# Moving the adjacency's high part and the transposed x to the end of SBUF in a graph layer with a routed feed-forward layer

## The chip, the cores and the metric

The kernel runs on one core of one Trainium2 chip. Its time is the device time of one launch in microseconds (us); three executions of the kernel before gave 429.51, 429.66 and 430.4 us, median 429.66. A profiled execution is a fourth one, with its own time.

## What is computed

The input is x, 16 samples of 512 rows of 256 float32 values, and adj, a 512 x 512 integer matrix.

```python
def gnn(x, adj, W, b):                    # W: 256 x 512, halves Wi and Wj
    mi = jnp.einsum('bkd,od->bko', x, Wi)
    mj = jnp.einsum('bkd,od->bko', x, Wj)
    deg = adj.sum(axis=1)
    return deg[None, :, None] * (mi + b) + jnp.einsum('ij,bjo->bio', a, mj)

def ffn(x, W1, b1, W2, b2, Wg, bg):       # 8 experts, 256 -> 512 -> 256
    idx = argmax(x @ Wg + bg)             # one expert for each row
    return relu(x @ W1[idx] + b1[idx]) @ W2[idx] + b2[idx]

x = x + gnn(layernorm(x), adj, gnn_W, gnn_b)
x = x + ffn(layernorm(x), W1, b1, W2, b2, Wg, bg)
```

## The kernel before, in words

Each float32 matrix is split into a high part (rounded to the type float32r) and a low part (the rest, in the same type). A product is the sum of three products of parts: high by high, high by low, low by high. So each logical matmul is three of TensorE's. In each of them one operand is stationary (loaded by LDWEIGHTS, 128 columns) and the other is moving. In the rows of the profile `out<-a,b` of a matmul names the moving operand a and the stationary one b.

**The graph stage** goes over 16 samples (line 545). For each of four blocks of 128 rows of a sample:

- `proj_j` and `proj_i` (line 497) multiply x by the weights. Stationary are slices of x's transposed parts `xt_hi` and `xt_lo`, moving are `gw_h` and `gw_l` (264 columns for j, 272 for i). That is 6 matmuls each.
- `agg` (lines 514 and 518) multiplies the adjacency by mj of the sample before. Stationary is `adj_h`, moving are `mj_h` and `mj_l` (264 columns): 8 matmuls, and one ahead of them with `deg_w` stationary. The entries of adj are small whole numbers, so `adj_l` is not used here (line 645).

ScalarE reads the products out of PSUM (668, 677, 679), VectorE makes the low parts (819, 823) and adds the aggregate (829), GpSimd adds mi (1196), computes the inverse deviations (1179, 1188) and scatters the finished rows by expert into DRAM (1204). The layer norm and the gating run a sample or two behind.

**The expert stage** takes each expert's rows in tiles of 256. The first three tiles are of expert 0 and written out (559 to 574), the rest run in loops over the experts (619). There are 36 tiles, 19 of even experts and 17 of odd ones. For a tile:

- `first_layer` (line 592): 24 matmuls, the expert's W1 parts stationary, the transposed rows `zt_h` and `zt_l` moving (256 columns).
- `transpose_rows` (line 582): 4 transposes of the next tile's rows `zn`.
- `second_layer` (line 603): 24 matmuls, the hidden parts `hh` and `hl_` stationary, the W2 parts moving (256 columns).

An expert's weights lie in a pair of buffers, high and low, W1 and W2 one behind the other. Even experts use `ew_h0` and `ew_l0`. Odd experts use the memory of `xt_hi` and `xt_lo`, which the graph stage has done with by then. In the profile an odd expert's weights so have the names xt_hi and xt_lo. Everything is ordered by semaphores; the order of instructions on each engine is written out in the program.

**Where the buffers lie.** Every buffer takes the same range in all 128 partitions. The allocator hands them out one behind the other in the order of the calls of `sb`, so a buffer's place follows from the sizes ahead of it. In KB from the start of a partition, added up from that list (each start rounded up to 32 bytes):

| buffer | KB before | KB after | size |
|---|---|---|---|
| adj_h | 5.4 | 180.2 | 8 |
| gw_h, gw_l | 33.5 to 42 | 25.5 to 34 | 4.25 each |
| xt_hi (odd experts, high) | 91.2 | 188.2 | 8 |
| xt_lo (odd experts, low) | 99.2 | 196.2 | 8 |
| mj_h, mj_l | 107 to 124 | 83 to 100 | 4.1 each, two of each |
| x1 | 132 to 149 | 108 to 125 | 4.2 each, four |
| rt | 149.8 | 125.8 | 16.3 |
| zn, zt_h, zt_l | 166.1, 168.1, 170.1 | 142.1, 144.1, 146.1 | 2 each |
| hr, hh, hl_ | 172.1, 176.1, 180.1 | 148.1, 152.1, 156.1 | 4 each |
| ew_h0 (even experts, high) | 188.2 | 164.2 | 8 |
| ew_l0 (even experts, low) | 196.2 | 172.2 | 8 |

Of the kernel before, what the change touches and what calls it, by code (L numbers as in the profile page):

```python
# [6 lines left out]
F32R = mybir.dt.float32r  # L7
# [7 lines left out]
P = 128  # L15
# [9 lines left out]
def moe_gnn_kernel(nc, x, x_t, adj_t, gnn_w, gnn_b, gnn_b_cols, w1, b1_cols, w2, b2, wg_cols, bg, out):  # L25


    B, S, D = x.shape
    E, _, H = w1.shape
    T = B * S  # L30
    NT = S // P
    KD = D // P
# [8 lines left out]
    W1N, W2N = KD * H, KH * D  # L41
# [9 lines left out]
    with ExitStack() as ctx:  # L51
        def sb(name, shape, dt=F32):
            return ctx.enter_context(nc.sbuf_tensor(name, shape, dt))
# [42 lines left out]
        filling = sb("filling", [P, TH, ROW])  # L96


        adj_h = sb("adj_h", [P, NT, S], F32R)
        adj_l = sb("adj_l", [P, NT, S], F32R)  # L100
        deg_row = sb("deg_row", [32, S])
        deg_w = sb("deg_w", [P, S], F32R)
# [36 lines left out]

        xin = [sb(f"xin{i}", [P, NT, GX]) for i in range(XINS)]  # L140
        xt = [sb(f"xt{i}", [P, KD, S]) for i in range(2)]
        xt_hi = sb("xt_hi", [P, 2, KD * S], F32R)
        xt_lo = sb("xt_lo", [P, 2, KD * S], F32R)
        xt_h = [xt_hi[:, i, :].rearrange("p (k s) -> p k s", k=KD) for i in range(2)]
        xt_l = [xt_lo[:, i, :].rearrange("p (k s) -> p k s", k=KD) for i in range(2)]
        mj_h = [sb(f"mj_h{i}", [P, NT, GX], F32R) for i in range(2)]
        mj_l = [sb(f"mj_l{i}", [P, NT, GX], F32R) for i in range(2)]
        mi = [sb(f"mi{i}", [P, NT, GX]) for i in range(2)]
# [26 lines left out]
        y = sb("y", [P, TH, D])  # L175
        tok_early = sb("tok_early", [P, TH], I32)
        tok = sb("tok", [P, TH], I32)
        ew_h = [sb("ew_h0", [P, W1N + W2N], F32R)[:], xt_hi[:].rearrange("p i n -> p (i n)")]
        ew_l = [sb("ew_l0", [P, W1N + W2N], F32R)[:], xt_lo[:].rearrange("p i n -> p (i n)")]
        w1_h = [w[:, 0:W1N].rearrange("p (k n) -> p k n", k=KD) for w in ew_h]  # L180
        w1_l = [w[:, 0:W1N].rearrange("p (k n) -> p k n", k=KD) for w in ew_l]
        w2_h = [w[:, W1N:].rearrange("p (k n) -> p k n", k=KH) for w in ew_h]
# [1110 lines left out]
```

## Time and profile before

| | |
|---|---|
| median of the runs shown | 429.66 us |
| the profiled execution, its own time | 428.65 us |
| its span, first to last instruction | 426.9 us |
| TensorE matmul busy | 410.0 us, 96% |
| TensorE weight load busy | 400.4 us, 94% |
| VectorE, ScalarE, GpSimd busy | 323.4, 253.5, 289.8 us |
| mean granted TensorE clock | 0.987 of full speed |

PE is TensorE's matmul side, PEld its weight loads, DVE VectorE, ACT ScalarE, POOL GpSimd. Matmuls are pipelined: a matmul's own duration (some 280 ns) is more than twice the distance from one matmul's start to the next one's, and it is this distance that makes up the time.

### The profile page before, as it was taken

The page shows a single profiled execution, that of the slowest core. Times are in us where ns is not written, and L with a number is a line of the kernel's source. Part 1 is how long each engine was busy: PE and PEld are TensorE (multiplying, and loading weights), DVE is VectorE, ACT ScalarE, POOL GpSimd, SP SyncE. Part 2 cuts the span into 40 slices and gives each one's busy share as a digit, 9 for nine tenths or more (in the row PEclk, how much of TensorE's full clock was granted, in tenths as well). Part 3 has the DMA queues.
Part 4 walks back from the last instruction along what each step waited for, and adds up shares of the span by engine and source line. Part 5 has one row for each costly group of instructions (what it writes and reads, how often), then busy time and mean ns, then how long its engine had stood idle before and what let it go on. Part 6 is the DMA issues. An engine that isn't in the chain of part 4 may idle for free.

```text
span 426.9 us, 11721 instructions
## 1 busy us (share of the span) xinstructions
PE 410.0 (96%) x3386; PEld 400.4 (94%) x3386; DVE 323.4 (76%) x869; ACT 253.5 (59%) x606; POOL 289.8 (68%) x315
## 2 busy tenths in 40 slices
PE   9899999999999999989989999999999999999990
PEld 5699999999999999988989999999999999999990
DVE  4859988888888888877868776677677877786560
ACT  5854444444445555346476877677667766776660
POOL 5266788888888888877446666666666657666562
PEclk9999999999999999999999999999999999999996
DMA  7982444444444441137446454362253514221110
GB/s 258 332 287 102 150 148 150 150 149 142 150 147 149 150 150 51 51 114 226 127 123 213 149 177 138 102 206 87 83 193 99 173 62 125 84 87 37 49 51 3
DMA packets 40486, 57.86 MB, mean 136 GB/s; under 512 B 4734, under 2 KB 29182, under 8 KB 40448
## 3 DMA queue, kind: packets, MB, share of 16 engines
q1 hardware_dynamic: 29536, 35.22, 26.1%
q0 software_dynamic: 6624, 16.92, 11.1%
q10 hardware_dynamic: 4288, 5.25, 3.8%
q8 instruction: 19, 0.31, 0.3%
q14 instruction: 19, 0.16, 0.1%
HBM read 38.07 MB, written 20.62 MB: 137 GB/s over the span
## 4 chain that ended last, share of the span: by engine, by line
PE 55%; POOL 23%; issue 14%; DVE 4%; DMA 1%; POOLq 1%; ACT 1%; DVEq 0%; ACTq 0%
PE ao_ps L603 22%; PE pj_ps L592 11%; PE pi_ps L592 11%; POOL expert_rows L1204 10%; POOL x L1196 8%; PE zt_ps L582 3%; POOL rs L1179 3%; PE pi_ps L497 2%; PE pj_ps L497 2%; PE ao_ps L518 2%; DMA out<-y,tok 1%; PE zt_ps L425 1%; POOL x L1188 1%; POOL out L1161 1%; POOL ds L1184 1%
## 5 line engine op out<-in xcount | busy, mean ns | idle before, releaser
L1161 POOL DMA_INDIRECT out<-y,tok x72 | 75.5, 1048 | 65.6 <-DVE y L983 53.4
L1204 POOL DMA_INDIRECT expert_rows<-x,slot_i x64 | 69.0, 1078 | 18.4 <-issue 16.6
L966 DVE TENSOR_TENSOR hl_<-hr,hh 128x256 fp32r<-128x256 f32 x144 | 61.0, 426 | 23.8 <-ACT hh L757 19.5
L668 ACT ACTIVATE mj_h<-pj_ps,rs 128x264 fp32r<-128x264 f32 x64 | 30.7, 481 | 66.1 <-PE pj_ps L497 64.5
L754 ACT ACTIVATE hr<-pj_ps,b_t 128x256 f32<-128x256 f32 x72 | 34.2, 475 | 56.4 <-PE pj_ps L592 56.4
L518 PE MATMUL ao_ps<-mj_l,adj_h 128*128 128x264 f32 x256 | 65.5, 286 | 0.0
L518 PE MATMUL ao_ps<-mj_h,adj_h 128*128 128x264 f32 x256 | 65.5, 285 | 0.0
L1253 POOL TENSOR_TENSOR res<-rt,b_sb 128x512 f32<-128x512 f32 x33 | 42.8, 1296 | 17.5 <-DVE hl_ L966 10.7
L1196 POOL TENSOR_TENSOR x<-xin,mi 128x528 f32<-128x528 f32 x32 | 44.7, 1396 | 12.0 <-ACT xin L679 11.9
L518 PEld LDWEIGHTS ao_ps<-mj_l,adj_h 128*128 128x128 f32 x256 | 48.6, 190 | 0.0
L518 PEld LDWEIGHTS ao_ps<-mj_h,adj_h 128*128 128x128 f32 x256 | 48.5, 190 | 0.0
L603 PE MATMUL ao_ps<-ew_h,hh 128*128 128x256 f32 x152 | 44.1, 290 | 0.5 <-DVE hl_ L966 0.4
L744 ACT ACTIVATE zn<-rt 128x256 f32 (+1 forms) x76 | 41.2, 591 | 2.8 <-DMA rt<-expert_rows 2.8
L603 PE MATMUL ao_ps<-ew_l,hh 128*128 128x256 f32 x152 | 42.4, 279 | 0.0
L603 PE MATMUL ao_ps<-ew_h,hl_ 128*128 128x256 f32 x152 | 42.4, 279 | 0.0
L677 ACT ACTIVATE mi<-pi_ps,ds 128x264 f32<-128x264 f32 x64 | 30.7, 481 | 16.2 <-PE pi_ps L497 16.2
L603 PE MATMUL ao_ps<-xt_hi,hh 128*128 128x256 f32 x136 | 39.5, 290 | 0.0
L754 ACT ACTIVATE hr<-pi_ps,b_t 128x256 f32<-128x256 f32 x72 | 34.7, 482 | 6.6 <-PE pi_ps L592 5.2
L603 PE MATMUL ao_ps<-xt_hi,hl_ 128*128 128x256 f32 x136 | 38.1, 280 | 0.0
L603 PE MATMUL ao_ps<-xt_lo,hh 128*128 128x256 f32 x136 | 38.1, 280 | 0.0
L497 PE MATMUL pj_ps<-gw_h,xt_hi 128*128 128x264 f32 x128 | 36.9, 289 | 0.6 <-DVE mj_l L823 0.6
L497 PE MATMUL pi_ps<-gw_h,xt_hi 128*128 128x272 f32 x128 | 36.8, 288 | 0.5 <-ACT xin L679 0.5
(184 smaller groups left out, 1347.3 us busy)
## 6 DMA issues: line engine op xcount, KB each, us to landing
rt<-expert_rows SPq DMA_DIRECT2D x38, 260.0 KB
xt<-x_t SPq DMA_DIRECT2D x16, 512.0 KB, 4.9
xin<-x SPq DMA_DIRECT2D x16, 512.0 KB, 4.0
stage<-L_ffn_W ACTq DMA_DIRECT2D x10, 512.0 KB, 4.4
stage<-L_ffn_W SPq DMA_DIRECT2D x6, 512.0 KB, 8.4
expert_rows<-filling SPq DMA_DIRECT2D x9, 260.0 KB
out<-y,tok POOLq DMA_INDIRECT x72
stage<-adj_t SPq DMA_DIRECT2D x2, 512.0 KB, 7.3
```

The source lines that it names most:

```text
L497: m = pe.matmul(bank, xpart[b % 2][:, d, tokens], gw[:, first + d, 0:width], start=(k == 0), stop=(k == 3 * KD - 1))
L518: m = pe.matmul(bank, (adj_h, adj_l)[a][:, j, tokens], mj[b % 2][:, j, :], start=False, stop=(j == NT - 1 and a == parts[-1] and mj is mj_l))
L592: m = pe.matmul(h_ps[c], w[:, d, c * P:(c + 1) * P], zt[:, d, :], start=(n == 0 and d == 0), stop=(n == 2 and d == KD - 1))
L603: m = pe.matmul(y_ps[t], hid[:, c, t * P:(t + 1) * P], w[:, c, :], start=(c == 0 and hid is hh and k == 0), stop=(c == KH - 1 and hid is hl_))
L668: act.activation(mj_h[b % 2][:, t, :], pj_ps[t % 2][:, 0:GX], ACT.Identity, scale=rs1[b % 2][:, t:t + 1]).then_inc(s_mjh, 1)
L744: act.activation(zn[:, t, :], row[:, 0:D], ACT.Identity, scale=row[:, D + 1:D + 2], bias=row[:, D + 2:D + 3]).then_inc(s_zn, 1)
L754: act.activation(hr[:, c, :], h_ps[c], ACT.Relu, bias=b1_t[:, e * KH + c:e * KH + c + 1]).then_inc(s_hr, 1)
L966: dve.tensor_tensor(hl_[:, c, :], hr[:, c, :], hh[:, c, :].bitcast(F32), ALU.subtract).then_inc(s_hl, 1)
L1161: pool.indirect_dma_start(out=out_rows, out_offset=bass.IndirectOffsetOnAxis(ap=tokens.bitcast(U32), axis=0), in_=values, in_offset=None, ...
L1196: pool.tensor_tensor(x1[b % X1S][:, ts, 0:GX], xin[b % XINS][:, ts, :], mi[b % 2][:, ts, :], ALU.add).then_inc(s_q, 1)
L1204: pool.indirect_dma_start(out=rows, out_offset=bass.IndirectOffsetOnAxis(ap=slot_i[b % 2][:, t:t + 1].bitcast(U32), axis=0), in_=x1[b % X1 ...
L1253: pool.tensor_tensor(res[:], rt[:, bass.ds(g % RING, 1), :, 0:D].rearrange("p a t d -> p (a t) d"), b2_sb[:, e * D:(e + 1) * D].unsqueeze( ...
```

## The change

Only the order in which buffers are allocated changes. `adj_h`, `xt_hi` and `xt_lo` are now the last three. All that lay behind them moves down, by 8 KB what lay between adj_h and xt_hi, by 24 KB what lay behind xt_lo. `ew_h0` and `ew_l0` get names, and the lists of views are made after them. No instruction is added, removed or reordered.

```diff
-        adj_h = sb("adj_h", [P, NT, S], F32R)
         adj_l = sb("adj_l", [P, NT, S], F32R)
...
         xt = [sb(f"xt{i}", [P, KD, S]) for i in range(2)]
-        xt_hi = sb("xt_hi", [P, 2, KD * S], F32R)
-        xt_lo = sb("xt_lo", [P, 2, KD * S], F32R)
-        xt_h = [xt_hi[:, i, :].rearrange("p (k s) -> p k s", k=KD) for i in range(2)]
-        xt_l = [xt_lo[:, i, :].rearrange("p (k s) -> p k s", k=KD) for i in range(2)]
...
         tok = sb("tok", [P, TH], I32)
-        ew_h = [sb("ew_h0", [P, W1N + W2N], F32R)[:], xt_hi[:].rearrange("p i n -> p (i n)")]
-        ew_l = [sb("ew_l0", [P, W1N + W2N], F32R)[:], xt_lo[:].rearrange("p i n -> p (i n)")]
+        ew_h0 = sb("ew_h0", [P, W1N + W2N], F32R)
+        ew_l0 = sb("ew_l0", [P, W1N + W2N], F32R)
+
+        adj_h = sb("adj_h", [P, NT, S], F32R)
+        xt_hi = sb("xt_hi", [P, 2, KD * S], F32R)
+        xt_lo = sb("xt_lo", [P, 2, KD * S], F32R)
+        xt_h = [xt_hi[:, i, :].rearrange("p (k s) -> p k s", k=KD) for i in range(2)]
+        xt_l = [xt_lo[:, i, :].rearrange("p (k s) -> p k s", k=KD) for i in range(2)]
+        ew_h = [ew_h0[:], xt_hi[:].rearrange("p i n -> p (i n)")]
+        ew_l = [ew_l0[:], xt_lo[:].rearrange("p i n -> p (i n)")]
```

## Rows read from the trace of the kernel before

**Rows 1.** The page: the span, and each engine's busy time.

```profile
span 426.9 us, 11721 instructions
PE 410.0 (96%) x3386; PEld 400.4 (94%) x3386; DVE 323.4 (76%) x869; ACT 253.5 (59%) x606; POOL 289.8 (68%) x315
```

**Rows 2.** Busy time by stretch: ten samples of the graph stage, from aggregate to aggregate.

```profile
core 0: us, PE busy (x) PEld busy (x) DVE busy (x) ACT busy (x) POOL busy (x), PEclk, DMA share, GB/s
67.00:174.90 107.90, 107.90 (x902) 106.77 (x901) 92.99 (x272) 53.68 (x144) 92.46 (x90) 1.00 0.39 138
```

**Rows 3.** The chain of waits, 257 to 284 us: start us, us, what.

```profile
261.30 2.83 PE ao_ps L603 x24
264.12 1.37 PE pj_ps L592 x12
265.50 1.37 PE pi_ps L592 x12
266.87 0.44 PE zt_ps L582 x4
267.30 2.83 PE ao_ps L603 x24
...
276.14 1.44 PE pj_ps L592 x12
277.57 1.44 PE pi_ps L592 x12
279.01 0.44 PE zt_ps L582 x4
279.45 2.82 PE ao_ps L603 x24
```

**Rows 4.** The same chain, 245 to 258 us.

```profile
252.02 1.41 PE pj_ps L592 x12
253.44 1.42 PE pi_ps L592 x12
```

**Rows 5.** First layer's instructions, PE: count, duration min/median/max, first and last start.

```profile
L592 PE MATMUL pi_ps<-zt_h,ew_h x76: 276/276/283, 194.1 to 394.1; 128*128 128x256 f32 x76
L592 PE MATMUL pi_ps<-zt_h,xt_hi x68: 278/282/286, 222.7 to 412.5; 128*128 128x256 f32 x68
```

**Rows 6.** Second layer's instructions, PE.

```profile
L603 PE MATMUL ao_ps<-ew_h,hl_ x152: 276/279/281, 195.7 to 397.8; 128*128 128x256 f32 x152
L603 PE MATMUL ao_ps<-xt_hi,hl_ x136: 277/280/283, 224.8 to 416.3; 128*128 128x256 f32 x136
```

**Rows 7.** The graph stage's projections (L497) and aggregate (L518), PE.

```profile
L497 PE MATMUL pj_ps<-gw_l,xt_hi x128: 282/284/294, 10.5 to 182.0; 128*128 128x264 f32 x128
L497 PE MATMUL pi_ps<-gw_l,xt_hi x128: 282/287/292, 19.0 to 182.8; 128*128 128x272 f32 x128
L518 PE MATMUL ao_ps<-mj_h,adj_h x256: 278/284/422, 24.4 to 191.1; 128*128 128x264 f32 x128
```

**Rows 8.** Who waited for whom, 67 to 175 us: total us, times, longest.

```profile
POOL expert_rows L1204 <- issue: 10.9, 40, 0.3
POOL x L1188 <- DVE ve L841: 3.9, 10, 0.4
DVE x L829 <- PE ao_ps L518: 8.5, 10, 0.9
```

**Rows 9.** ScalarE splits expert weights: even experts' buffer, then odd experts'.

```profile
L686 ACT ACTIVATE ew_h<-stage x12 | 7.4, 621 | 0.0
L686 ACT ACTIVATE xt_hi<-stage x12 | 7.4, 619 | 0.0
```

## The prediction

> **What bounds the kernel now.** I read the page's busy times first. The matmul side of TensorE is busy for 410.0 of 426.9 us, its weight loads for 400.4 us, and every other engine for much less [rows 1]. In ten samples of the graph stage PE has no idle time at all, while VectorE is busy for 92.99 and GpSimd for 92.46 of 107.90 us [rows 2]. In the expert stage the chain of waits holds nothing but PE pieces [rows 3]. So the time is a number of matmuls times the distance from one start to the next, and a change that leaves every instruction in place can act only through that distance.
>
> The second reading is therefore what the distance depends on. The chain gives it for long runs. A first layer (24 matmuls) is two pieces of 12. With an even expert's weights a piece takes 1.37 us, 114.2 ns a matmul. With an odd expert's it takes 1.44 us, 120.0 ns [rows 3]. The two run the same code on the same shapes, with the same moving operand; they differ in where the stationary weights lie, at 188 to 204 KB or at 91 to 107 KB. Some even tiles, most of them the first ones of an expert, need 1.415 us a piece, 117.9 ns [rows 4]; I count 6 of 19 along the chain, so the mean of even tiles is (13 x 114.2 + 6 x 117.9)/19 = 115.4 ns. The durations of single matmuls say the same. Even experts have a median equal to their minimum, 276 ns, with 283 as the highest; for odd experts the minimum is 278 and the median 282 [rows 5]. A second layer takes 2.83 us for 24, 117.9 ns, for both kinds, less 0.01 us for odd ones [rows 3], with medians of 279 and 280 [rows 6]. Its stationary operands lie at 176 to 184 KB for both kinds, and its moving weights at 188 or 91 KB: where the moving operand lies hardly shows.
>
> The graph stage has the same look as an odd first layer. Ten samples take 107.90 us, or 10.79 us each [rows 2], for 48 projections and 36 aggregate matmuls. Their durations have medians of 284 (264 columns), 287 (272 columns) and 284 ns [rows 7]. Eight more columns at 2.4 GHz (granted clock 1.00 in the stretch) are 3.3 ns, so against the 276 ns of an undisturbed 256-column matmul these are 284 - 279.3 = 4.7, 287 - 282.7 = 4.3 and again 4.7 ns too long, while odd first layers are 6 and second layers 3 to 4 too long. All of them have stationary operands below 110 KB.
>
> So I take this reading: a matmul's pace gets slower the lower its stationary operand lies. The steps seen, in ns per start: 114.2 to 117.9 (mean 115.4) at 188 to 204 KB, 117.9 at 176 to 184 KB, 120.0 at 91 to 107 KB.
>
> **The change part by part.**
>
> 1. *Projections.* 4 x 12 x 16 = 768 matmuls, whose stationary slices go from 91-107 KB to 188-204 KB, the very place of the even experts' weights. The difference of the two first layers is 120.0 - 115.4 = 4.6 ns. 768 x 4.6 = 3.5 us. Bounds: nothing if the moving operand at 25 to 34 KB holds the pace, 768 x 4.7 = 3.6 us by the excess in the durations.
>
> 2. *Aggregate.* 32 x 16 = 512 matmuls, adj_h from 5-13 KB to 180-188 KB. That is mostly the place of the second layer's operands, so the price is 120.0 - 117.9 = 2.1 ns: 1.1 us. Bounds: 0, and 512 x 4.7 = 2.4 us.
>
> 3. *First layers of odd experts.* 17 x 24 = 408 matmuls, again from 91-107 to 188-204 KB: 408 x 4.6 = 1.9 us. Bounds: 408 x 2.1 = 0.9 us if they fall in with the slow even tiles, 408 x 5.8 = 2.4 us if they all run like the fast ones. It is the best supported term, as after the change these matmuls are what the even ones were before, except that zt lies 24 KB lower.
>
> 4. *First layers of even experts.* 19 x 24 = 456 matmuls, from 188-204 down to 164-180 KB. The nearest place with a row is that of the second layer, at 117.9 ns: a loss of 456 x 2.5 = 1.1 us. Bounds: 0 if 164 KB is high enough, 456 x 4.6 = 2.1 us if it counts as low.
>
> 5. *Second layers.* 36 x 24 = 864 matmuls, hh and hl_ from 176-184 to 152-160 KB. Between 180 KB (117.9) and 99 KB (120.0) a straight line gives 24/81 x 2.1 = 0.6 ns, 0.5 us lost. Bounds: a gain of 864 x 3.7 = 3.2 us if all of them took the fast pace, which the minimum of 276 ns shows they can [rows 6], and a loss of 864 x 2.1 = 1.8 us.
>
> 6. *All else.* The buffers of the other engines move by 8 to 24 KB, and ScalarE and VectorE write adj_h and x's parts at a new place. ScalarE's split takes 621 ns into the buffer at 188 KB and 619 into the one at 91 KB [rows 9], so place costs it nothing. What lies before the graph stage's steady part, the passage between the stages and the tail keep their lengths.
>
> Sum: 3.5 + 1.1 + 1.9 - 1.1 - 0.5 = 4.9 us less.
>
> *Does another engine take up the gain?* In the graph stage the first to look at is GpSimd. Of its 107.90 - 92.46 = 15.4 us of idle time in ten samples, 10.9 are "issue", gaps between its scatters that wait for nobody; only 3.9 us, 0.39 us a sample, are a wait for VectorE [rows 8]. GpSimd thus needs 10.40 of the 10.79 us of a sample. Terms 1 and 2 ask for 4.6/16 = 0.29 us a sample, which still fits. More than 0.39 would not: GpSimd would be the bound. VectorE waits 0.85 us a sample for the aggregate [rows 8] and is not near. In the expert stage, GpSimd and the rest have more room: the chain never leaves PE [rows 3].
>
> The profiled execution took 428.65 us, 1.75 more than its span, so it would become 423.75. It lies 1.0 us below the median of the runs shown, 429.66; the forecast for that median is 429.66 - 4.9 = 424.8 us.
>
> *A rule against this.* The rows show weight loads of one shape in front of matmuls at 114.2 and at 120.0 ns [rows 3]. The Trainium skill ("TensorE: Matmul & The Clock Gate", section "LDWEIGHTS (loading the stationary operand)") says that a weight load takes a time set by its number of columns, P/1.2 ns, and by nothing else; no place in memory enters. By that rule all five terms are nothing and the time stays at 429.7 us. What the rows would then need is another difference between even and odd tiles, which is the second rival.
>
> **The rivals.**
>
> *Fast pace throughout, with GpSimd as the bound.* Everything stationary above some height below 164 KB runs at 114.2 ns, and the slow tiles come from something else. The graph stage would ask for 1280 x 4.7 = 6.0 us, 0.38 a sample, just at GpSimd's limit, so 5.7 us come of it; odd first layers give 2.4 us, even ones 0 to 0.9. Together -8.1: 421.5 us. For it: the 276 ns minima in all expert rows. Against it: second layers at 176 KB run at 117.9 ns in nearly all tiles.
>
> *Place of the stationary operand decides nothing.* Even and odd tiles differ in something that the change leaves as it is (the order of the code, the parity of the loop). Then the time is 429.7 us. For it: the even tiles that run at 117.9 ns from the same place as those at 114.2 [rows 3, 4]. Against it: every odd tile has 120.0.
>
> *The distance between the operands decides.* The fast case is the one in which the two lie closest, 20 to 34 KB apart; odd first layers are 61 to 79 KB apart. After the change even tiles keep their distance, odd ones come to 42 to 58 KB, and the graph stage's operands stay far apart. Only term 3 is left, in part: about -1.5 us, 428.2 us.
>
> *Slower.* In the graph stage the low moving operands (gw and mj, which go even lower) hold the pace, so terms 1 and 2 give nothing, and 144 to 184 KB already counts as low for the expert stage. Even first layers lose 2.1 us, second layers 1.8 us, odd first layers give 1.9 us: +2.0, 431.7 us. It decides from the point at which terms 1 and 2 together give less than 2.0 us, 1.6 ns a matmul. Against it: second layers do not care where the moving operand lies [rows 6].
>
> **How the numbers follow.** Chances: the forecast's case, with a time between 423.2 and 427 us, 0.46; fast throughout (421 to 423.2) 0.17; distance alone 0.12; no effect 0.15; slower 0.10. The predicted time is that of the first, 424.8 us. The range leaves out the slower case and a little below the fast one: 420.8 to 429.9 us. A change under 0.2% (0.9 us) can't be told from none here. Faster by more is the forecast, the fast case and nearly all of the distance case less its weak end: 0.75. Within 0.2% are the case of no effect and a part of the others: 0.15. Slower: 0.10.
>
> **What would show it right or wrong.** In the profile after:
> - first-layer pieces of 12 with odd weights: 1.37 to 1.42 us (1.44 if place is nothing); with even weights: near 1.41 (1.37 if 164 KB is high enough, 1.44 if it is low);
> - second layers: 2.83 to 2.85 us for 24;
> - durations of L497 and L518 down by 2 to 4 ns, and a sample of the graph stage near 10.5 us instead of 10.79;
> - GpSimd's wait for VectorE at L1188 near 0.1 us a sample. At 0 with PE waiting, GpSimd has become the bound.
>
> The prediction is wrong at its root if the odd first layers stay at 1.44 us, and in its largest terms if the graph stage's sample stays at 10.79 us.

## The result and the profile after

The changed kernel takes 427.34 us (median of 22 runs, 425.93 to 431.8), the kernel before 430.0 us in the runs beside it. The ratio is 0.9952, with a 95% interval of 0.9935 to 0.9969, so by the ratio the gain is 2.1 us, from 1.3 to 2.8; the two medians lie 2.7 us apart. The forecast gain was 4.9 us. The sign was right and the time, 427.34 us, lies in the range, but by the ratio the gain was less than half of the forecast one.

The one profiled execution of the changed kernel was among its long ones (429.28 us, span 427.5), so its span can't be read against that of before. Its pace, the distance from one matmul's start to the next one's, can. The line numbers of the profile are now 3 higher. First the stretch of ten samples in the graph stage (columns as in [rows 2]):

```profile
67.00:174.40 107.40, 107.40 (x902) 106.30 (x901) 92.97 (x272) 53.79 (x144) 92.55 (x90) 1.00 0.40 139
```

And GpSimd's wait for VectorE in it (total us, count, longest):

```profile
POOL x L1191 <- DVE ve L844: 3.2, 10, 0.4
```

The same 902 matmuls take 107.40 us instead of 107.90 [rows 2]: 0.05 us a sample. GpSimd's wait went from 3.9 to 3.2 us [rows 8], far from zero. Next the chain of waits in the expert stage (start us, us, what), two tiles of an even expert and, from 332.17 on, two of an odd one:

```profile
320.16 1.38 PE pj_ps L595 x12
321.53 1.37 PE pi_ps L595 x12
322.90 0.44 PE zt_ps L585 x4
323.33 2.83 PE ao_ps L606 x24
...
332.17 1.37 PE pj_ps L595 x12
333.55 1.37 PE pi_ps L595 x12
334.91 0.44 PE zt_ps L585 x4
335.35 2.83 PE ao_ps L606 x24
```

An odd expert's first layer now takes 1.37 us a piece as an even one's does; before it was 1.44 [rows 3]. And the matmuls' own durations (count, ns min/median/max, first and last start):

```profile
L595 PE MATMUL pi_ps<-zt_h,ew_h x76: 276/276/281, 192.7 to 395.1; 128*128 128x256 f32 x76
L595 PE MATMUL pi_ps<-zt_h,xt_hi x68: 276/276/281, 222.0 to 413.3; 128*128 128x256 f32 x68
L500 PE MATMUL pj_ps<-gw_l,xt_hi x128: 281/283/293, 10.4 to 181.5; 128*128 128x264 f32 x128
L500 PE MATMUL pi_ps<-gw_l,xt_hi x128: 283/287/293, 19.1 to 182.2; 128*128 128x272 f32 x128
L521 PE MATMUL ao_ps<-mj_h,adj_h x256: 279/284/291, 24.5 to 190.3; 128*128 128x264 f32 x128
```

The odd first layers went from 278/282/286 [rows 5] to 276/276/281. The graph stage stands where it was, 283, 287 and 284 against 284, 287 and 284 [rows 7]. So the gain is in the odd first layers, and a little in the graph stage.

For a finer measure I took the distance from each matmul's start to the next one's of the same kind, all of the trace, without those over 150 ns (waits, and the few matmuls around 190 to 194 us that ran at a granted clock of 0.50). The table has the mean in ns for every kernel of this study. The columns j and i are the two projections, "even first" to "odd second" are the two layers with even and with odd experts' weights, and "sample" is the time of one sample in the graph stage, over ten of them. The last column gives what I call the low bits: the moving operand's start minus the stationary one's, modulo 128 bytes, for the even first layers, the odd first layers and the second layers (even; odd). The starts are added up from the sizes in each kernel.

| kernel | j | i | aggregate | even first | odd first | even second | odd second | sample us | low bits: first even, first odd, second |
|---|---|---|---|---|---|---|---|---|---|
| before | 122.4 | 124.8 | 122.3 | 115.3 | 119.8 | 117.4 | 117.4 | 10.79 | 64, 96, 64; 32 |
| after | 121.7 | 125.4 | 121.7 | 114.6 | 114.6 | 117.7 | 117.8 | 10.74 | 64, 64, 64; 64 |
| e2, xt alone | 121.7 | 125.4 | 121.7 | 114.3 | 114.2 | 117.2 | 117.8 | 10.74 | 64, 64, 64; 64 |
| e3, adj_h alone | 122.3 | 124.7 | 122.3 | 115.3 | 119.8 | 117.6 | 117.4 | 10.79 | 64, 96, 64; 32 |
| e4, all high | 122.4 | 125.1 | 121.9 | 119.9 | 120.0 | 119.8 | 119.9 | 10.76 | 0, 0, 0; 0 |
| e6, 32 bytes | 121.8 | 125.2 | 121.8 | 114.6 | 114.2 | 117.8 | 117.8 | 10.76 | 64, 64, 64; 64 |
| e7, 96 bytes | 122.4 | 124.8 | 122.3 | 115.3 | 119.8 | 117.2 | 117.4 | 10.79 | 64, 96, 64; 32 |
| e8, graph at 64 | 122.2 | 126.1 | 121.2 | 114.4 | 114.1 | 117.5 | 117.8 | 10.77 | 64, 64, 64; 64 |
| e9, graph at 0 | 123.3 | 126.4 | 121.8 | 114.4 | 114.3 | 117.2 | 117.8 | 10.81 | 64, 64, 64; 64 |
| e11, after again | 121.7 | 125.3 | 121.7 | 114.7 | 114.2 | 117.5 | 117.5 | 10.74 | 64, 64, 64; 64 |
| e12, second at -64 | 121.6 | 125.3 | 121.7 | 116.4 | 116.8 | 115.1 | 114.1 | 10.74 | 64, 64, 64; 64 |
| e13, first at +64 | 121.7 | 125.3 | 121.7 | 117.1 | 116.7 | 117.5 | 116.5 | 10.74 | 64, 64, 64; 64 |

### The profile page after: what moved, and what is told of

Read it like the earlier page. It is cut to its first block, busy times and chain, and to the rows that moved or that the text cites. A ratio compares the mean times of both kernels' runs of the same rounds, so it can differ in the third digit from the quotient of the medians.

```text
span 427.5 us, 11721 instructions
## 1 busy us (share of the span) xinstructions
PE 407.5 (95%) x3386; PEld 396.3 (93%) x3386; DVE 328.3 (77%) x869; ACT 253.8 (59%) x606; POOL 290.9 (68%) x315
## 4 chain that ended last, share of the span: by engine, by line
PE 38%; POOL 23%; issue 16%; DMA 12%; DVE 3%; SPq 2%; POOLq 2%; ACT 2%; DVEq 0%; ACTq 0%
PE ao_ps L606 15%; POOL expert_rows L1207 10%; POOL x L1199 8%; PE pj_ps L595 8%; PE pi_ps L595 7%; DMA out<-y,tok 6%; DMA rt<-expert_rows 4%; POOL rs L1182 3%; PE zt_ps L585 2%; PE pi_ps L500 2%; PE pj_ps L500 2%; PE ao_ps L521 2%; DMA b_t<-L_ffn_b_cols 2%; POOL out L1164 1%; DVE y L986 1%
## 5 line engine op out<-in xcount | busy, mean ns | idle before, releaser
L1164 POOL DMA_INDIRECT out<-y,tok x72 | 76.1, 1056 | 70.4 <-DVE y L986 58.2
L969 DVE TENSOR_TENSOR hl_<-hr,hh 128x256 fp32r<-128x256 f32 x144 | 60.1, 426 | 18.6 <-ACT hh L760 14.2
```

The lines of the kernel that those rows point to most:

```text
L969: dve.tensor_tensor(hl_[:, c, :], hr[:, c, :], hh[:, c, :].bitcast(F32), ALU.subtract).then_inc(s_hl, 1)
L1164: pool.indirect_dma_start(out=out_rows, out_offset=bass.IndirectOffsetOnAxis(ap=tokens.bitcast(U32), axis=0), in_=values, in_offset=None, ...
```

## The experiments

### Does height count at all? A grid of places, and the parts of the change alone

**e1, a grid of places.** Only this loop, over 13 buffers 16 KB apart:

```python
for s in range(PLACES):
    for m in range(PLACES):
        warm(1)
        for n in range(24):
            st = places[s][:, (n % 16) * P:(n % 16 + 1) * P]
            mv = places[m][:, (n % 4) * 512:(n % 4) * 512 + COLS]
```

> Not the kernel: a program that leaves out the whole computation and only loads 13 equal buffers of 8 KB, at 0, 16, 32, ..., 192 KB of each partition (pa to pm), and then runs 24 matmuls (float32r, 128x128 stationary, 256 columns moving, as in a first layer) for each of the 169 pairs of stationary and moving buffer, with no other engine at work. Theory H (the stationary operand's height, as predicted): 24 matmuls take 24 x 114.2 + 0.16 = 2.90 us with the stationary in pm or pl and about 24 x 120 + 0.16 = 3.04 us with it in pa to pf, whatever the moving buffer. Theory B (both operands have to lie above some border between 124 and 144 KB): 2.90 to 2.99 us where both are above it, 2.95 to 3.05 where either is below. Theory N (place decides nothing): all 169 within 0.03 us.

The durations of two far corners and one near pair (moving, stationary):

```profile
L70 PE MATMUL ps<-pm,pa x24: 278/283/467, 65.5 to 68.4; 128*128 128x256 f32 x24
L70 PE MATMUL ps<-pm,pl x24: 278/283/467, 507.8 to 510.8; 128*128 128x256 f32 x24
L70 PE MATMUL ps<-pa,pm x24: 278/283/467, 510.9 to 513.9; 128*128 128x256 f32 x24
```

With the first six matmuls of each pair left out, the mean distance lies between 119.6 and 120.0 ns in all 169 pairs. Theory H, on which the whole sum of the prediction rests, fell with this one run, and so did theory B. N held here, and yet place did something in the real kernel. What this grid had kept fixed was that any two of its operands lie a multiple of 512 bytes apart.

**e2, xt alone.** In the cuts of e2 and e3 the comments are added here, to say where a buffer lies before and after.

```diff
-        xt_hi = sb("xt_hi", [P, 2, KD * S], F32R)    # and xt_lo, at 91 and 99 KB
+        xt_hi = sb("xt_hi", [P, 2, KD * S], F32R)    # and xt_lo, behind ew_l0
```

> The kernel before with xt_hi and xt_lo alone as the last buffers (188 and 196 KB), adj_h left at 5.4 KB. Theory H and theory B: odd first layers at 114.6 ns a matmul as in the changed kernel, against 119.8; projections as in the changed kernel (121.7 and 125.4 ns for j and i), aggregate as before (122.3); so the time is the changed kernel's, within 0.5 us: about -2 us. Theory N2 (adj_h's move made the gain): no change.

The ratio to the kernel before was 0.9934 (0.9899 to 0.9968), 427.16 us: the whole gain of the change.

**e3, adj_h alone.**

```diff
-        adj_h = sb("adj_h", [P, NT, S], F32R)        # at 5.4 KB
+        adj_h = sb("adj_h", [P, NT, S], F32R)        # the last buffer
```

> The kernel before with adj_h alone as the last buffer (196 KB); xt_hi and xt_lo go down 8 KB, to 83 and 91 KB. Theory H and B: odd first layers stay near 119.8 ns, aggregate goes from 122.3 to about 121.7 ns, so at most 0.3 us of 430 is gained: ratio 0.999 to 1.001. Theory N2: -2 us.

The aggregate stayed at 122.3 ns though adj_h went up by 190 KB. The ratio was 0.9976 (0.9952 to 1.0000); its interval is too wide to exclude the gain of the change. The trace shows none of it: every column of the table is within 0.2 ns of the kernel before, and both profiles have a span of 426.9 us.

**e4, every operand of the large matmuls at the end.**

The buffers deg_w, gb_rows, gw_h, gw_l, mj_h, mj_l, zn, zt_h, zt_l, hh, hl_, ew_h0, ew_l0, adj_h, xt_hi and xt_lo are allocated last, in this order.

> All operands of the large matmuls, stationary and moving (deg_w, gb_rows, gw, mj, zn, zt, hh, hl_, the expert weights, adj_h, xt_hi and xt_lo), lie together at the end, from 123 KB up. Theory B: the graph stage now has both operands above the border, and its matmuls lose their excess: 117 ns (264 columns) and 120 ns (272) at best, 121 and 124.5 at the slower of the two even paces, so 1280 matmuls give up to 6 us more than the change, with GpSimd's limit at 5.7. Theory H: the moving operand's place decides nothing, so the graph stage stays at 121.7, 125.4 and 121.7 ns, and the time is the changed kernel's.

It was slower than before: 432.05 us, ratio 1.0055 (1.0032 to 1.0079). The chain shows where, two tiles of odd experts:

```profile
327.77 1.44 PE pj_ps L594 x12
329.21 1.44 PE pi_ps L594 x12
330.65 0.44 PE zt_ps L584 x4
331.08 2.88 PE ao_ps L605 x24
```

Even first layers (119.9 ns) and second layers (119.8) had become as slow as the grid. Neither B nor H allows that. In this layout all operands start at the same address modulo 128, as in the grid. That gave the next theory.

### The low bits of the difference

**e5, a grid of low bits.** The loop of e1, with the operands read from small offsets of otherwise equal buffers.

> The first grid gave one pace for all 169 pairs of places, so height is out; in it the two operands' addresses always differed by a multiple of 512 bytes. Theory D: what counts is the difference of the two start addresses in its low bits. In the kernels so far it was, modulo 128 bytes (moving less stationary), 64 for the first layers at 113.9 or 117.8 ns, 96 for those at 119.8, 0 for the expert stage of the kernel with all operands high (119.9) and for the first grid (119.7). This program leaves out the whole computation. It runs 24 matmuls of 256 columns for each pair of 8 stationary buffers, read from offsets of 0, 16, 32, 48, 64, 96, 128 and 256 bytes (sa to sh), and 20 moving ones, from 0, 4, 16, 32, 48, 64, 80, 96, 112, 128, 160, 192, 224, 256, 288, 320, 352, 384, 416 and 448 bytes (ma to mt); then, for sa alone, the second layer's pattern, 264 and 272 columns. Theory D: 24 matmuls in 2.90 us where the difference is 64 modulo 128, 3.03 to 3.05 where it is 0, between them elsewhere. Theory A (the stationary operand's own alignment): the pace goes by the s buffer alone. Theory N: all equal at 119.7 ns.

The chain, first for sa (offset 0) with moving offsets 0, 4, 16 and 32, then for se (offset 64) with 0 and 4:

```profile
33.24 2.86 PE ps L66 x24
...
36.33 2.94 PE ps L66 x24
...
39.50 2.85 PE ps L66 x24
...
42.58 2.83 PE ps L66 x24
...
279.25 2.75 PE ps L66 x24
...
282.23 2.88 PE ps L66 x24
```

By mean distance, the first six matmuls of each pair left out: of the 25 pairs whose difference is 64 modulo 128, 10 ran at 113.3 or 113.4 ns, 14 at 117.8 and one at 118.3. Of the other 135 none was below 114.5, and their mean was 118.9 (the 25 at 0: mean 119.4). So a part of theory D held: there is a quick pace of 113.4 ns, and only a difference of 64 modulo 128 reached it. Its forecast that each of them has it failed, and so did theory A. Nor is 64 always the better choice: the 25 pairs at a difference of 32 had a mean of 117.8 ns (116.6 to 120.0), no worse than the slower 15 pairs at 64. Which pairs at 64 were quick follows their difference modulo 256: with the moving start 64 bytes below the stationary one 8 of 11, with it 64 above 2 of 14. The second layer's pattern, run on the 20 pairs with sa, gave the same 20 values within 0.1 ns. At 264 columns the 20 pairs with sa ran at 120.0 to 123.5 ns, at 272 columns at 123.3 to 126.8:

```profile
585.91 2.90 PE ps L82 x24
...
589.04 2.94 PE ps L82 x24
...
592.22 2.88 PE ps L82 x24
```

These are the widths of the graph stage (L82 is the loop with 264 columns, moving offsets 0, 4 and 16). There is no 114 or 117 ns among them. The mean of these 20 pairs was 118.4 ns at 256 columns, 121.4 at 264 and 125.2 at 272.

**e6, 32 bytes in the kernel before.**

```diff
+        sb("gap_a", [P, 8])
         xt_hi = sb("xt_hi", [P, 2, KD * S], F32R)
         xt_lo = sb("xt_lo", [P, 2, KD * S], F32R)
+        sb("gap_b", [P, 24])
```

> The kernel before with 32 bytes put ahead of xt_hi and 96 behind xt_lo: no buffer but these two changes its low bits, and none its height. Theory D: odd first layers (stationary now 32 modulo 128, zt 96: difference 64) go from 119.8 to 113.9 to 117.8 ns, all of the change's gain, about -2 us (ratio 0.993 to 0.997). Height theory: no change.

**e7, 96 bytes in the changed kernel.**

```diff
+        sb("gap_a", [P, 24])
         xt_hi = sb("xt_hi", [P, 2, KD * S], F32R)    # the changed kernel
```

> The changed kernel with 96 bytes put ahead of xt_hi, so that xt_hi and xt_lo lie as high as in it but at 0 modulo 128, as in the kernel before. Theory D: odd first layers back at 119.8 ns and the projections at 122.4 and 124.8; the time is that of the kernel before (ratio 0.998 to 1.002). Height theory: the changed kernel's 0.995.

Two odd tiles' first layers, first of e6 and then of e7:

```profile
335.70 1.37 PE pj_ps L594 x12
337.07 1.37 PE pi_ps L594 x12
```

```profile
338.77 1.44 PE pj_ps L596 x12
340.21 1.44 PE pi_ps L596 x12
```

e6 had a ratio of 0.9946 (0.9925 to 0.9967), e7 one of 1.0008 (0.9993 to 1.0022). 32 bytes give all of the change's gain with no buffer moved by more than 128 bytes, and 96 bytes take it away with every buffer as high as the change put it. In both, every column of the table is within 0.4 ns of the kernel with the same low bits. This settles the cause: in the change it was the start of xt_hi and xt_lo modulo 128 that went from 0 to 32, by accident of the sizes ahead of them, against a zt at 96.

The table shows one thing more. The aggregate does not read xt_hi or xt_lo, yet its pace goes with their low bits and not with adj_h's place: 122.3 ns in before, e3 and e7 (xt at 0 modulo 128), 121.7 or 121.8 in after, e2 and e6 (xt at 32), though adj_h stays at 5.4 KB in e2 and e6. The projections just ahead of it do read them. How they act on the aggregate is not shown.

### Can the graph stage be had too?

In the kernels so far the differences in the graph stage are mixed, as the rows of gw (1088 bytes) and of mj (1056) are not multiples of 128. For e8 and e9 they are lengthened, and spacers make every difference in the graph stage 64 (e8) or 0 (e9), but for the matmul with deg_w, which stays at 64. The cut shows the first spacer and gw_h.

```diff
+        sb("gap_a", [P, 24])                                      # e9: 8
-        gw_h = sb("gw_h", [P, 2 * KD, GX + E], F32R)
+        gw_h = sb("gw_h", [P, 2 * KD, 288], F32R)                 # gw_l, mj_h, mj_l alike
```

> The changed kernel with the rows of gw_h, gw_l, mj_h and mj_l lengthened to 1152 bytes (a multiple of 128) and small spacers, so that in the graph stage too the moving operand always starts 64 bytes modulo 128 from the stationary one. In the grid of low bits, 264 columns took 120.0 or 120.9 ns a matmul at that difference, 272 columns 123.3 or 126.8 (the mean of the other 264-column cells is 121.5). Theory D: j projections from 121.7 to 120.0 to 120.9, aggregate the same, i projections between 123.3 and 126.8 against 125.4; so 896 matmuls give 0.7 to 1.5 us and the 384 i projections between -0.5 and +0.8 us more: 425.2 to 427.2 us, ratio to the kernel before 0.989 to 0.995. Theory D2 (low bits count only in the expert stage): as the changed kernel, 0.995.

> The same padding, with spacers that make the difference 0 modulo 128 in the graph stage. Theory D: by the grid's cells at 0 modulo 128 (120.9, 123.5, 120.0 and 123.3 ns at 264 columns, 126.8, 126.4, 125.5 and 126.6 at 272) j and aggregate near 122, i near 126.3: 0.5 to 1.5 us slower than the kernel with 64. Theory D2: the same as with 64.

Ten samples, first of e8, then of e9:

```profile
68.10:175.80 107.70, 107.70 (x902) 106.56 (x901) 92.88 (x271) 53.76 (x144) 92.48 (x90) 1.00 0.39 139
```

```profile
68.10:175.80 107.70, 107.70 (x899) 106.61 (x898) 92.48 (x270) 53.41 (x145) 92.09 (x91) 1.00 0.40 139
```

In 107.70 us e9's trace has 3 matmuls less. A sample is 10.77 us in e8 and 10.81 in e9: 0 is worse than 64, as D has it, but only by 0.04 us a sample, 0.6 in all, and neither is better than the mixed differences of the changed kernel (10.74). The ratios are 0.9988 (0.9965 to 1.0012) and 0.9983 (0.9962 to 1.0005). The forecast gain of 0.7 to 1.5 us over the changed kernel was wrong: the aggregate went from 121.7 to 121.2 ns, but j from 121.7 to 122.2 and i from 125.4 to 126.1. With 264 and 272 columns there is no quick pace to be had by the low bits that these runs tried.

### Two paces at one difference

**e10.** After one matmul of r x 32 columns, 24 matmuls on a pair of buffers, the r-th pair.

```python
for r in range(PAIRS):
    reset(32 * (r + 1))
    for n in range(24):
        o, q = 0 + n % 7 * P, 16 + n % 2 * 512     # elements of 4 bytes: moving 64 bytes above
```

> Leaves out the whole computation. 16 pairs of buffers (sa with ma, ..., sp with mp), each run after one bf16 matmul of 32, 64, ..., 512 columns: first with the moving operand 64 bytes above the stationary one (modulo 512), then 64 bytes below, then at 0, each time for 24 matmuls; then four runs of 120 matmuls at +64. At 64 modulo 128 the grid had cells at 113.4 ns and cells at 117.8. Theory S (two paces that hold themselves, chosen by how the stretch begins): both paces occur in each of the first two sets, by the column count of the matmul ahead, and the runs of 120 keep the one they begin with. Theory P (the sign of the difference chooses): one set is all 113.4, the other all 117.8. At 0 all 16 are near 119.7 by both.

The chain: three sets of the first loop (moving 64 above), two of the second (64 below), one of the third (0), and two of the runs of 120:

```profile
41.32 2.90 PE ps L69 x24
...
44.28 2.78 PE ps L69 x24
...
50.11 2.85 PE ps L69 x24
...
105.99 2.73 PE ps L76 x24
...
123.47 2.73 PE ps L76 x24
...
171.54 2.86 PE ps L83 x24
...
177.53 14.22 PE ps L90 x120
191.82 13.66 PE ps L90 x120
```

Above: 14 of 16 sets at 117.7 or 117.8 ns and two, behind the matmuls of 128 and 224 columns, at 113.4. Below: all 16 at 113.3 or 113.4. The four runs of 120 matmuls kept one pace from about the tenth matmul to the last, three 117.8 and one 113.3. At 0 it was 119.6 to 120.1. So each theory has a part: a pace holds itself once begun (S), and the sign tilts which one begins (P), as it does in e5. What chose the pace above is not separated, as each column count went with one pair of buffers. It does repeat: of the runs of 120, the quick one is that with the matmul of 128 columns and the pair that were quick among the 16.

**e12 and e13, the sign in the changed kernel.** Modulo 512, the moving zt lies 64 below the first layers' weights, and the moving weights lie 64 above hh and hl_.

```diff
+        sb("gap_a", [P, 32])
         hh = sb("hh", [P, KH, TILE], F32R)           # e12; in e13 ahead of zt_h instead
         hl_ = sb("hl_", [P, KH, TILE], F32R)
+        sb("gap_b", [P, 96])
```

> The changed kernel with 128 bytes put ahead of hh (and 384 behind hl_, so that all else keeps its low bits). In the run of the two paces, a moving operand 64 bytes below the stationary one (modulo 512) gave 113.4 ns a matmul in all 16 sets, 64 above gave 117.8 in 14 of 16. In the changed kernel a first layer's moving zt lies 64 below its weights (114.4 ns) and a second layer's moving weights lie 64 above hh and hl_ (117.7 ns). Here the second layers too have -64. Theory S (the sign sets the usual pace): second layers at 113.4 to 114.5 ns, 864 x 3.3 to 4.3 = 2.9 to 3.7 us less than the changed kernel, less whatever the landing of the output's scatters takes back: 423.5 to 426 us, ratio to the kernel before 0.984 to 0.991. Theory C (what comes before a second layer, the transposes, fixes its pace): second layers stay at 117.7 ns and the ratio at 0.995.

> The changed kernel with 128 bytes put ahead of zt_h (and 384 behind zt_l): the first layers' moving operand now lies 64 bytes above the stationary one, modulo 512, instead of 64 below. Theory S: first layers from 114.4 to 117.8 ns, 864 x 3.4 = 2.9 us slower than the changed kernel, ratio to the kernel before 0.998 to 1.004. Theory C: first layers stay at 114.4 ns, ratio 0.995.

The chain of e12, a tile and the next second layer:

```profile
235.99 2.74 PE ao_ps L608 x24
238.72 1.41 PE pj_ps L597 x12
240.14 1.42 PE pi_ps L597 x12
241.55 0.44 PE zt_ps L587 x4
241.99 2.74 PE ao_ps L608 x24
```

In e12 the second layers often did reach the quick pace (2.74 us, mean 115.1 and 114.1 ns), but the first layers lost it in most tiles (1.41 us), though nothing of theirs had moved in the low bits. In e13 the first layers went to 117.1 and 116.7, and some second layers, untouched, ran at 113.4. The ratio of e12 is 0.9957 (0.9934 to 0.9981), that of e13 0.9972 (0.9952 to 0.9991): no gain over the change, where theory S had forecast 0.984 to 0.991 for e12. By the table e12's layers take 1.0 us less than the changed kernel's; the times do not resolve that. Neither S nor C describes it alone. The sign tilts which of the two paces a layer has; that the layer ahead of it counts too is suggested by the layers that changed without being moved, and the rule is open.

### The long profile of the changed kernel

**e11**, the changed kernel once more.

> The changed kernel once more, for its expert stage. In its profile seven tiles took 6.2 to 6.8 us, with PE waiting for the landing of the output's scatters; the kernel with only xt moved had the same pace of matmuls and one such tile. If the long landings are chance, this profile has 0 to 2 such tiles and a span of 424 to 425.5 us. If they belong to the change, it has 5 or more and a span near 427.

Its span was 425.7 us, and one tile took over 6.2 us. So the long tiles of the first profile do not come with every execution of this kernel. In the first profile the chain had these pieces between 248 and 282 us, each the landing of a scatter of the output:

```profile
248.41 4.43 DMA out<-y,tok
255.78 3.83 DMA out<-y,tok
262.55 3.87 DMA out<-y,tok
269.36 3.57 DMA out<-y,tok
```

A tile's results can't be written over before the scatter of the tile before has landed. With 3.8 us that chain is 6.8 us long a tile, against PE's 6.0. Against the median of the profiles of e2, e6, e8, e9, e11 and e12 at the same tile, five of the seven cost 3.2 us together and the other two next to nothing. e13's profile had six tiles over 6.2 us, which cost 3.9 us; the six others had one to three and lost 0.9 us or less by them; those of before, e3, e4 and e7 had one or none. Whether a quicker PE makes the long landings likelier is not settled by so few profiles. e11's ratio, 0.9967 (0.9936 to 0.9998), overlaps that of the first comparison.

## Why the prediction was right in its sign and wrong in its size

1. *What bounds the kernel.* That PE's distance from start to start is the time held in the graph stage of every run and in most of the expert stage. It did not hold everywhere: the prediction took the chain of the expert stage never to leave PE, and in the first profile of the changed kernel and in e13's the landings of the output's scatters set the length of five or six tiles.

2. *What the distance depends on.* This step failed. The prediction read "slower the lower the stationary operand lies" out of three points [rows 3]. Its outer two, even and odd first layers, differ in their low bits (64 and 96) as well as in their height. The middle one, the second layers, has 64 (even) and 32 (odd), and at 64 there are two paces, as e5 and e10 show. e1 shows no effect of height, e6 and e7 show the whole effect without it. The observation itself, quick even and slow odd first layers by their buffers, was right, and a look at the addresses modulo small powers of two would have shown a second reading.

3. *Term 3, odd first layers,* forecast 1.9 us, measured 408 x (119.8 - 114.6) = 2.1 us. Right in size, and with it the forecast's sign, but by luck: the buffer took over not only the height of the even experts' weights but their low bits.

4. *Term 1, projections,* forecast 3.5 us. Measured 384 x 0.7 = 0.3 us gained in j and 384 x 0.6 = 0.2 lost in i: nothing. This is the term that made the size wrong. It carried the first layers' 4.6 ns over to 264 and 272 columns. The step under it took the undisturbed pace of the graph stage to be the quick pace of 256 columns plus 3.3 ns for eight more. On the mean of the 20 pairs of e5 eight columns do cost 3.0 ns, but the quick pace is missing: no pair with 264 columns ran below 120.0 ns and none with 272 below 123.3. So by the low bits tried there only 2.4 ns of the j projections' 122.4 could be had, and 1.5 of the i projections' 124.8.

5. *Term 2, aggregate,* forecast 1.1 us, measured 512 x 0.6 = 0.3 us, and e3 shows that adj_h's own move gave none of it (its low bits stay at 32); it went with the low bits of xt_hi and xt_lo. With what lies between the groups, the graph stage gave 16 x 0.05 = 0.8 us.

6. *Term 4, even first layers,* forecast a loss of 1.1 us, measured 456 x 0.7 = 0.3 us gained, from fewer slow tiles. *Term 5, second layers,* forecast a loss of 0.5, measured 864 x 0.35 = 0.3 lost. Both terms rested on height alone, and had no cause behind them.

7. *Sum.* Graph stage 0.8, odd first layers 2.1, even ones 0.3, second layers -0.3: 2.9 us by the trace, against 2.1 (1.3 to 2.8) by the runs. The interval reaches to 2.8, and the medians lie 2.7 apart. The profiles show where a single execution strays from this. From the first matmul of the fifth tile to that of the last tile, before, e3 and e7 took 188.7 to 189.0 us, e2, e6, e11 and e12 186.9 to 187.0, and the first profile of the changed kernel 190.4. The first four tiles took 29.7 to 31.7 us, long and short ones with either pace. How often the long landings come, and so what they cost the median, is open.

8. *GpSimd as the next bound* was not tried by the change: its wait only fell by 0.07 us a sample. *The rule against it*, the Trainium skill's ("TensorE: Matmul & The Clock Gate", section "LDWEIGHTS (loading the stationary operand)"), is a formula with the number of columns as its only term; that height has no part in the pace held in e1. (By the formula a load of 128 columns would be an estimated 106.7 ns; the loads recorded in e1 last 191 ns on the mean, each overlapping its neighbours.) For low bits another sentence of the Trainium skill bears on it: the same page, "TensorE: Matmul & The Clock Gate", says under "Step-by-step: what each phase is for" that PE reads its two operands through independent ports, and that loading the next weights takes no read bandwidth from the running matmul. By that alone the relative start of the two should not matter. Here the pace goes from 113.4 ns (64 below) to 119.6 or more (equal starts) in e10, with the same buffers; the measurement decides. The runs do not show why.

9. *The rivals.* "The distance between the operands decides" forecast 428.2 us from term 3 alone, and of all cases came nearest to the time. That too was luck: it meant the distance in KB, and in e1 operands 16 KB and 192 KB apart run alike, while in e6 a shift by 32 bytes does it. "Place decides nothing" fell with the odd first layers, 1.37 instead of 1.44 us a piece.

## What to carry to other kernels

Where float32r matmuls of 256 columns with a weight load each are the bound, look at the starts of both operands modulo 128 bytes: with the moving start 64 bytes below (modulo 256) the quick 113.4 ns came in 8 of 11 pairs of e5 and in all 16 sets of e10, with it 64 above mostly 117.8, and with equal starts 119.6 to 120.1 in e1, e4 and e10 (116.7 to 120.1 in e5). A change of sizes or of allocation order anywhere ahead of an operand moves these bits, so a difference of 0.5 to 1% between two layouts (0.9946 for e6, 1.0055 for e4) need not come from what was meant to change. And a correlation with few points in a trace (quick buffer, slow buffer) should be tested against every property in which the buffers differ; a grid of all pairs costs one run.

## What was not expected of the hardware

- The pace depends on the relative start of the moving and the stationary operand: 10 of 25 pairs at 64 modulo 128 ran at 113.4 ns, none of 135 others below 114.5. Height does nothing: 119.6 to 120.0 ns in all 169 pairs, with equal low bits.
- At one and the same difference there are two paces, 113.4 and 117.8 ns, which hold themselves for at least 100 matmuls. The moving operand 64 bytes below favours the quick one, 64 above the slow one.
- A moving operand that starts at 4 bytes ran at 121.9 to 123.5 ns with the stationary one at 0, 16, 128 or 256, slower than any 16-byte step from the same stationary ones but one (123.8); with the other four it ran at 119.9 to 120.1.
- 264 columns cost 120.0 ns at best where 256 cost 113.4, so the best cells lie 6.6 ns apart, though the means of the 20 pairs lie only 3.0 apart (118.4 and 121.4).

Why the low bits matter inside the chip is not shown by these runs, nor what makes a difference of 64 quick.
